# Edge attributes loaded from the input by tile numbers in place of staged gathers

### Which function is being tuned?

```python
s = x_l[src] + x_r[dst] + (e_attr @ W_e.T).reshape(-1, HEADS, DIMS)
alpha = jnp.einsum('ehc,hc->eh', jax.nn.leaky_relu(s, NEG_SLOPE), att)
amax = jax.ops.segment_max(alpha, dst, num_segments=n)
ex = jnp.exp(alpha - amax[dst])
denom = jax.ops.segment_sum(ex, dst, num_segments=n)
out = jax.ops.segment_sum((ex / (denom[dst] + 1e-16))[..., None] * x_l[src], dst, num_segments=n)
# loop_attr: the mean of edge_attr over each dst, the attribute of the self loops
```

### What does the change do?

Staging is taken out: the scratch arrays `eat_d` and `ea_d`, the gathers, the stores and their set-up. The tile numbers of the list go to a table in SBUF (`TP`), one word for a step: the first tile of one pair plus 1024 times the first tile of the other (a pair's two items are consecutive tiles). SyncE reads the word into registers for each load and issues two loads, of two tiles each, from the input.

```diff
+        TP = kept("g_tp", [1, ITEMS // IG], I32)
...
-                sp.dma_start(tl_d[0:ITEMS].rearrange("(c p) -> c p", p=128), turned[CH:2 * CH, :]).then_inc(s["i_stored"], 16)
+                sp.dma_start(tl_d.rearrange("(c p) -> c p", p=128), turned[CH:2 * CH, :]).then_inc(s["i_tl_d"], 16)
...
+                sp.wait_ge(s["i_tl_d"], 16)
+                sp.dma_start(TI[0:1, :], tl_d.unsqueeze(0)).then_inc(s["i_tl"], 16)
...
-                        p.indirect_dma_start(out=eaT[:, :], out_offset=None, in_=g["eaT"], in_offset=at).then_inc(s["i_ea"], 16)
-                        p.indirect_dma_start(out=ea[:, :], out_offset=None, in_=g["ea"], in_offset=at).then_inc(s["i_ea"], 16)
...
-                        a.dma_start(eat_d[0:128, :], eaT[:, :]).then_inc(s["i_ea_out"], 16)
-                        a.dma_start(ea_d[0:128, :], ea[:, :]).then_inc(s["i_ea_out"], 16)
...
+                def tiles_packed():
+                    v.wait_ge(s["i_tl"], 16)
+                    then(v.tensor_copy(tf[:, :, :], TI[:, :].rearrange("p (n i j) -> p n i j", i=2, j=2)[:, :, :, 0]))
+                    then(v.tensor_scalar(tf[:, :, 1], tf[:, :, 1], 1024.0, None, ALU.mult))
+                    then(v.tensor_tensor(tf[:, :, 0], tf[:, :, 0], tf[:, :, 1], ALU.add))
+                    v.tensor_copy(TP[:, :], tf[:, :, 0])
...
-                    def attributes_of(base, c, k):
-                        sp.dma_start(LT[WN:128, k, :, :], eat_d[four(base, c), :].rearrange("i (c e) -> c i e", c=ED)).then_inc(s[f"a_eat{k}"], 16)
+                    def tiles_of(base, c):
+                        at = base + c
+                        both = sp.value_load(TP[0:1, (slice(at, at + 1) if isinstance(at, int) else bass.ds(at, 1))], min_val=0, max_val=1024 * NTE + NTE)
+                        return [bass.ds(sp.snap(n).with_bounds(min_val=0, max_val=NTE), 2) for n in (both & 1023, both >> 10)]
+
+                    def attributes_of(tiles, k):
+                        for h, two in enumerate(tiles):
+                            sp.dma_start(LT[WN:128, k, 2 * h:2 * h + 2, :], g["eaT"][two, :].rearrange("i (c e) -> c i e", c=ED)).then_inc(s[f"a_eat{k}"], 16)
+
+                    def features_of(tiles, k):
+                        for h, two in enumerate(tiles):
+                            sp.dma_start(M[:, k, 2 * h:2 * h + 2, EA0:EA0 + ED], g["ea"][two, :].rearrange("i (e c) -> e i c", c=ED)).then_inc(s[f"b_ea{k}"], 16)
...
                     def slot(i, base, t):
-                        if exists(base, t, 0) and t == TILES_AT:
-                            wait(sp, "s_gathered", 32 * i, 0)
-                            sp.dma_start(TIX[:, :], tl_d[staged(i)].unsqueeze(1)).then_inc(s["s_tiles"], 16)
-                        elif exists(base, t, 0) and t == STORE_AT:
-                            sp.wait_ge(s["s_gathered"], 32 * i + 32)
-                            sp.dma_start(eat_d[staged(i), :], STG[:, 0, :]).then_inc(s["s_staged"], 16)
-                            sp.dma_start(ea_d[staged(i), :], STG[:, 1, :]).then_inc(s["s_staged"], 16)
-                        elif exists(base, t, 0) and t == RING - attributes_ahead:
-                            wait(sp, "s_staged", 32 * i, 0)
                         if exists(base, t, 0):
...
                             nodes_of(base, t + 2, t % 2)
+                            tiles = tiles_of(base, t + attributes_ahead)
                             wait(sp, "a_scored1", base, t - 2)
-                            attributes_of(base, t + attributes_ahead, (t + attributes_ahead) % LTS)
+                            sp.sem_inc(s["a_free"], 1)
+                            attributes_of(tiles, (t + attributes_ahead) % LTS)
...
                         if exists(base, t, -WEIGH):
+                            tiles = tiles_of(base, t - WEIGH)
                             wait(sp, "b_summed1", base, t - WEIGH - 1)
-                            sp.dma_start(M[:, t % 2, :, EA0:EA0 + ED], ea_d[four(base, t - WEIGH), :].rearrange("i (e c) -> e i c", c=ED)).then_inc(s[f"b_ea{t % 2}"], 16)
+                            sp.sem_inc(s["b_free"], 1)
+                            features_of(tiles, t % 2)
...
-                        if t == GATHER_AT:
-                            p.wait_ge(s["s_tiles"], 16 * i + 16)
-                            wait(p, "s_staged", 32 * i, 0)
-                            p.sem_inc(s["a_seen"], 1)
-                            for n, a in enumerate((g["eaT"], g["ea"])):
-                                p.indirect_dma_start(out=STG[:, n, :], out_offset=None, in_=a,
-                                                     in_offset=bass.IndirectOffsetOnAxis(ap=TIX[:, 0:1], axis=0)).then_inc(s["s_gathered"], 16)
```

More of the change, by code:

```diff
@@ L48 @@
 ITEMS = 128 * CH
-RI = IG * RING
-STAGED = RI * (ROUNDS + 2)
 ZSLOTS = NT * D // (IG * GD)
@@ L809, in graph_attention @@
 def graph_attention(nc, s, zone, XS, ident, x, xn_d, g, sums_d, scratch, ln1, ln1_of, scale0):
-    key_d, dl_d, eat_d, ea_d, xl_d, wl_d, tl_d, breaks_d, any_d = (scratch[n] for n in ("key", "dl", "eat", "ea", "xl", "wl", "tl", "breaks", "any"))
+    key_d, dl_d, xl_d, wl_d, tl_d, breaks_d, any_d = (scratch[n] for n in ("key", "dl", "xl", "wl", "tl", "breaks", "any"))
     by_head = lambda a: a.rearrange("p (h d) -> p h d", h=GH)
@@ L870, in graph_attention @@
             WI = sb("i_wi", [1, ITEMS], I32)
+            TI = sb("i_ti", [1, ITEMS], I32)
             wf = sb("i_wf", [1, ITEMS // IG, 2])
+            tf = sb("i_tf", [1, ITEMS // IG, 2])
             src_i = sb("i_src_i", [128, CH, TE], I32)
@@ L879, in graph_attention @@
             anyb = sb("i_anyb", [128, 2, CH])
-            eaT = sb("i_eaT", [128, ED * TE])
-            ea = sb("i_ea", [128, ED * TE])
             edge = sb("i_edge", [1, 2])
-            beyond = sb("i_beyond", [1, STAGED - ITEMS], I32)
             anyT = sb("i_any_turned", [2 * CH, 128])
@@ L904, in _ @@
                 sp.dma_start(we[:, :], g["W_e_wide"]).then_inc(s["p_w_e"], 16)
-                sp.wait_ge(s["i_const"], 7)
+                sp.wait_ge(s["i_const"], 6)
                 sp.dma_start(key_d[0:1].unsqueeze(0), edge[0:1, 0:1]).then_inc(s["i_key_d"], 16)
                 sp.dma_start(key_d[ITEMS * TE + 1:ITEMS * TE + 2].unsqueeze(0), edge[0:1, 1:2]).then_inc(s["i_key_d"], 16)
-                sp.dma_start(tl_d[ITEMS:STAGED].unsqueeze(0), beyond[:, :]).then_inc(s["i_stored"], 16)
                 def xl_part(n):
@@ L941, in _ @@
                 sp.wait_ge(s["p_we"], 16)
-                sp.wait_ge(s["i_stored"], 16 * 6)
+                sp.wait_ge(s["i_stored"], 16 * 4)
                 sp.wait_ge(s["p_xl_d"], 16 * (NW // XW))
@@ L967, in _ @@
                         a.activation(XL[:, w, :], pP[0:WN, w % 4, 0:GD], ACT.Copy).then_inc(s["p_xl"], 1)
-                    if q == NG - 2:
-                        a.wait_ge(s["i_ea"], 32)
-                        a.dma_start(eat_d[0:128, :], eaT[:, :]).then_inc(s["i_ea_out"], 16)
-                        a.dma_start(ea_d[0:128, :], ea[:, :]).then_inc(s["i_ea_out"], 16)
                 for n in range(CH):
@@ L974, in _ @@
                     a.activation(DLX[:, n * 128:(n + 1) * 128], pX[(CH + n) % 2], ACT.Copy).then_inc(s["i_dl_out"], 1)
-                a.wait_ge(s["i_ea_out"], 32)
                 a.wait_ge(s["p_xn_d"], 32 * NG)
@@ L989, in _ @@
                 p.memset(one28[:, :], 1.0).then_inc(s["i_const"], 1)
-                p.memset(beyond[:, :], NTE).then_inc(s["i_const"], 1)
-                p.wait_ge(s["i_const"], 7)
+                p.wait_ge(s["i_const"], 6)
                 p.affine_select(out=upto[:, :], in_=one28[:, 0:NW], compare_op=ALU.is_ge, fill=0.0, base=0,
@@ L1009, in _ @@
                         rstd_of(3)
-                    elif k == 1:
-                        at = bass.IndirectOffsetOnAxis(ap=tile_i[:, 0:1], axis=0)
-                        p.indirect_dma_start(out=eaT[:, :], out_offset=None, in_=g["eaT"], in_offset=at).then_inc(s["i_ea"], 16)
-                        p.indirect_dma_start(out=ea[:, :], out_offset=None, in_=g["ea"], in_offset=at).then_inc(s["i_ea"], 16)
                     elif k == 2:
@@ L1138, in _ @@
                 v.wait_ge(s["i_ends"], 32)
-                v.wait_ge(s["i_const"], 7)
+                v.wait_ge(s["i_const"], 6)
                 v.tensor_scalar(below[:, 1, :], ends_i[:, 1, :], wbase[:, 0:1], None, ALU.is_lt)
@@ L1221, in between @@
                         v.tensor_tensor(ok[:, 0, :, :], ok[:, 0, :, :], dst_f[:, :, :], ALU.mult).then_inc(s["i_key"], 1)
+                    elif w == FLAGS - 2:
+                        tiles_packed()
                     elif w == FLAGS:
@@ L1272, in graph_attention @@
                 OH = sb("b_oh", [TE, 2, IG, WN])
-                TIX = sb("a_tix", [RI, 1], I32)
-                STG = sb("a_stage", [RI, 2, ED * TE])
                 node = sb("a_node", [128, 1])
@@ L1281, in graph_attention @@
                 block = c.enter_context(nc.Block())
```

(36 more changed lines are left out.)

### Where does the old version spend its time?

One profiled execution on the slowest core, in us unless ns is written; L12 is line 12 of the kernel. 1 busy time (PEld: TensorE's weight loads), 2 busy tenths in 40 slices (PEclk: granted clock), 3 DMA queues, 4 the chain that ended last, 5 costly groups with the idle time before them and its releaser, 6 DMA issues. The chain is left out here.

```text
span 3556.1 us, 50889 instructions
## 1 busy us (share of the span) xinstructions
PE 3082.4 (87%) x13644; PEld 2441.0 (69%) x13645; DVE 1828.4 (51%) x3687; ACT 1502.2 (42%) x4920; POOL 1193.9 (34%) x1148
## 2 busy tenths in 40 slices
PE   6688887888888888867899899989999989999989
PEld 4465565655566566546677777767777778888878
DVE  5666676666766667776443644553374434111002
ACT  2167677667667667764122212311231212222222
POOL 4556566556655666402210310030020001222210
PEclk9889999999999999988999999999999979999999
DMA  7556566566666655623111101000100041333341
GB/s 225 149 144 148 143 152 147 146 147 145 147 144 148 145 149 144 130 77 97 30 29 40 30 8 35 26 8 1 37 17 23 1 156 57 118 117 119 123 136 44
DMA packets 288628, 345.06 MB, mean 97 GB/s; under 512 B 155176, under 2 KB 213655, under 8 KB 284512
## 3 DMA queue, kind: packets, MB, share of 16 engines
q1 hardware_dynamic: 232813, 174.79, 18.6%
q0 software_dynamic: 53632, 157.89, 17.1%
q10 hardware_dynamic: 2064, 10.81, 1.0%
HBM read 298.03 MB, written 44.37 MB: 96 GB/s over the span
## 5 line engine op out<-in xcount | busy, mean ns | idle before, releaser
L1429 POOL DMA_INDIRECT a_g<-xl_d,a_ix x480 | 474.4, 988 | 284.4 <-issue 122.0
L1463 PE MATMUL b_pM<-b_m,b_oh 128*112 128x281 f32 x1680 | 501.8, 443 | 44.4 <-DVE g_acc L1603 35.4
L1558 ACT ACTIVATE b_m<-a_g,c_pcx 128x64 f32<-128x64 f32 x1856 | 458.1, 333 | 17.2 <-issue 17.1
L1463 PEld LDWEIGHTS b_pM<-b_m,b_oh 128*112 128x112 f32 x1680 | 317.8, 195 | 173.1 <-issue 89.5
L1429 POOL DMA_INDIRECT XS<-xl_d,a_ix x344 | 337.1, 980 | 210.2 <-issue 91.6
L1596 DVE SCALAR_TENSOR_TENSOR a_r<-a_pS,g_attx 128x528 f32<-128x528 f32 x420 | 288.2, 701 | 181.2 <-remote 87.7
L2248 ACT ACTIVATE f_hid<-f_pH,f_b 128x256 f32<-128x256 f32 (+3 forms) x360 | 162.4, 451 | 452.1 <-PE f_pH L2142 444.8
L125 POOL TENSOR_TENSOR m_rstd<-m_ve,m_mhalf 125x5 f32<-125x5 f32 x41 | 47.9, 1169 | 902.3 <-DVE m_ve L111 902.3
L1558 ACT ACTIVATE b_m<-XS,c_pcx 128x64 f32<-128x64 f32 x1424 | 349.3, 333 | 2.0 <-issue 1.8
L424 PE MATMUL m_pH<-m_h,m_w 128*128 128x312 f32 (+1 forms) x1280 | 341.9, 428 | 7.7 <-DVE m_h L572 7.7
L424 PEld LDWEIGHTS m_pH<-m_h,m_w 128*128 128x128 f32 x1280 | 242.9, 190 | 101.6 <-issue 9.8
(11 more groups left out here) (405 smaller groups left out, 4815.8 us busy)
## 6 DMA issues: line engine op xcount, KB each, us to landing
a_db<-dl_d SPq DMA_DIRECT2D x212, 224.0 KB
f_w<-in_ffn_W1p SPq DMA_DIRECT2D x32, 1024.0 KB
m_w<-in_mix_W SPq DMA_DIRECT2D x8, 1024.0 KB
f_w<-in_ffn_W2p SPq DMA_DIRECT2D x8, 1024.0 KB
a_g<-xl_d,a_ix POOLq DMA_INDIRECT x480
a_lt<-eat_d SPq DMA_DIRECT2D x214, 32.0 KB
eat_d<-a_stage SPq DMA_DIRECT2D x15, 448.0 KB
ea_d<-a_stage SPq DMA_DIRECT2D x15, 448.0 KB
```

The lines of the kernel that those rows point to most:

```text
L1429: p.indirect_dma_start(out=gathered(t)[:, j, :], out_offset=None, in_=xl_d, in_offset=bass.IndirectOffsetOnAxis(ap=IX[:, t // BSTEPS, n:n ...
L1463: ins = pe.matmul(pM[0:WN, h, 0:MW], OH[:, b, j, :], M[:, b, j, :], start=(j == 2 * h), stop=(j == 2 * h + 1))
L1558: ins = a.activation(m[:, j, part], gathered(ts)[:, j, part], ACT.Copy, scale=of[:, first + j, h, 0:1])
```

### What were the times without the change?

| what | before |
|---|---|
| time, median of 3 runs | 3559.06 us (3557.8 to 3568.44) |
| the profiled execution: time, span | 3557.86 us, 3556.1 us |
| edge loop, as the profile shows it | from about 110 to about 1520 us |
| busy share of the span | TensorE 87%, VectorE 51%, ScalarE 42%, GpSimd 34% |
| staging gathers on GpSimd (L1415) | 15 rounds, 0.91 and 0.93 us each to issue |
| granted TensorE clock, mean | 0.938 |

### What did the forecast say?

It took TensorE as the edge loop's busiest engine, with about a sixth of the loop open to better supply. Sum: 3559 - 37 (staging) + 5 (later loads) - 3 (set-up) = 3524 us, range 3470 to 3580.

### Faster or slower?

The edit cost 5.8% of the run time.

| what | after | before, on the same chip |
|---|---|---|
| time, median | 3764.32 us (3755.63 to 3784.51, 9 runs) | 3559.72 us (3548.36 to 3573.37, 10 runs) |
| ratio to before | 1.0578, 95% interval 1.0553 to 1.0602 | |
| span of the profiled execution | 3756.2 us | 3556.1 us |
| edge loop, first score to last sum | 107.7 to 1735.0 us | 110.3 to 1541.2 us |
| span behind the loop | 2021.2 us | 2014.9 us |

The kernel became slower by 5.8%, about 205 us. The last three lines, read from the start and end of TensorE's instructions in the traces, place it: the loop takes 196.4 us more of a span that is 200.1 us longer, 7.75 us a step where it was 6.81. (The loop of the kernel before ends at 1541.2 us, some 20 us later than the "about 1520" given above.)

The account below looks back on a forecast made before the run.

Parts of the forecast that it names:

- TensorE leaves about 1 us of each step open to better supply: Edge loop: TensorE busy 330.42 of 400 us, so near 1 us of each 6.7 us step is open to better supply.
- staging was worth 37 us: Edge loop: removing gathers, stores and index load saves 2.5 us in each of 15 rounds, 37 us.
- the set-up gets about 3 us shorter: Set-up: loses two 1 MB gathers and stores, gains a round trip and four small operations; 3 us off.
- two loads and two reads put 2.3 us a step on SyncE: Each step: two more transfers at about 0.57 us and two table reads guessed at as much, 2.3 us on SyncE.
- SyncE had the idle time for it: Edge loop: SyncE waited 239.8 us of 1,050 before the feature loads alone, 1.5 us a step, with more idle elsewhere.
- later loads lose 5 us: Edge loop: SyncE's added work makes loads later, counted as 5 us lost.
- The way to a slower kernel: SyncE's reads well over 0.6 us, features late: 0.3 us a step, 63 us, ending near 3585 us; slower by over 0.3%: 0.24.

Follow-up runs that it names:

- 24.3 instructions a step: The change with one of its two table reads a step left out, the score's attributes addressed by the step's number: 3666.86 us, ratio 1.0234.
- 29.1: The change without table reads, its two loads each addressed by the step's number, plus ten semaphore increments a step on SyncE: 3715.47 us, ratio 1.0374.

### Why was the prediction wrong?

It forecast 3524 us, in a range to 3580; the time was 3764.32 us. The main cause is that SyncE, which issues the loads, was given more work than fits into a step. With 29.6 instructions a step instead of 12.1 its own time (all but its waiting) went from 3.13 to 7.35 us a step, more than the 6.65 us of a step with staging out and SyncE waiting again, and the feature loads, which it issues last in a step, came late. With the same number and size of loads addressed by the step's number, without a read (so not the right tiles), the kernel took 3551.42 us (0.9924 of the kernel before); with ten increments a step put in where the reads had been it took 3715.47 us (1.0374), and nothing else was changed between these two.

- **That TensorE leaves about 1 us of each step open to better supply: tested only in part.** With staging out and one load of each kind, SyncE waits 3.28 us a step again; the step was 6.65 us instead of 6.81, and TensorE was busy 340.92 of 400 us instead of 330.42. The rest of that 1 us was not reached by any run.
- **That staging was worth 37 us: held, at the low end of what was measured.** With staging out and one load of each kind in its place the kernel took 0.9871 of the kernel before (0.9845 to 0.9898), 36 to 56 us, the shorter set-up included.
- **That the set-up gets about 3 us shorter: held.** The first score starts at 107.7 us instead of 110.3.
- **That two loads and two reads put 2.3 us a step on SyncE: this is the step that failed.** It took one back-to-back issue (0.57 us) as the price of each of the four; the own time grew by 4.2 us. Part of SyncE's time is hanging: instants of 0.60 to 0.83 us that one instruction, or one gap between two, lasts. Without them its time went from 1.92 to 2.46 us a step by the second loads, 0.27 us each, and to 4.15 us by the reads with their masks, shifts and checks, 0.85 us each (the longer return of SyncE's loop is in this, 0.17 us a step). Together that is 2.2 us, so the forecast 2.3 us met this part by luck: the loads were priced too high and the reads too low. The other 2.0 us is hanging, which went from 1.21 to 3.20 us a step and for which the prediction had no term. It rose to 3.32 us by the second loads without a read, and to 3.50 us by reads added to the kernel before, whose loads are single: either addition brings it, and both together bring no more.
- **That SyncE had the idle time for it: right for 2.3 us, not for 4.2.** It waited 3.68 us a step before, more than the 1.5 us of the single row that the prediction counted; but the sum of both additions was over it. Each alone was cheap: the second loads 20 us, two reads a step in the kernel before 47 us; both together cost about 250 us over the kernel with staging out and one load of each kind.
- **That later loads lose 5 us: about 250 us instead.** TensorE's waits for the features went from 0.9 to 354.7 us.
- **The way to a slower kernel was named rightly** (reads well over 0.6 us, late features), but priced at 0.3 us a step. It was 1.1 us (7.75 less 6.65).

"Perfetto Trace Analysis" of the Trainium skill, section "What 'DMA-bound' means", counts the issuing engine's sequencer among what a DMA-bound kernel can be bound on, and looks for a track that is solid with DMA slices. SyncE here is that bound, with 0.40 us of waiting in a step of 7.75; but the slices are not solid: of 1,050 us only 247.8 are DMA issues, the sum of their durations from 400 to 1450 us; register and semaphore instructions take another 370.8 us, and most of the rest are gaps between instructions, without a wait.

Between the kernel with two loads and no read and the change the hanging hardly differs (3.32 and 3.20 us a step), so the 234 us or so that the reads cost come from their instructions and the longer return, not from more hanging. What stays open is what makes the instructions hang, and why either addition more than doubles it. Issuing the feature loads from another engine was not tried.

### What carries over to other kernels?

Before giving an issuing engine more to do, add up all of its waiting in the loop (not its longest wait) and all of its instructions: a load addressed by data is a table load, checks, masks and shifts as well as the issue. Here a second load of each kind, which brought SyncE to 19.1 instructions a step, cost 20 us, and the two reads on top of it, at 29.6, about 234 us. Here a loss that showed as "waiting for a DMA" on the busiest engine was a late issue: the issuer's own waiting had almost vanished (3.68 to 0.40 us a step), and with the same loads issued without reads TensorE waited 31.0 us for them instead of 354.7.

### What did the runs show of the hardware?

SyncE's instructions of every common kind (register moves and arithmetic, semaphore increments, table loads, DMA issues) hung for about 0.7 us now and then, in the kernel before too. One line of after, the register moves ahead of its transposed loads (shortest, median, longest ns), 400 to 1450 us:

```profile
L1348 SPq MOVE a_lt<-in_gnn_eaT x274: 3/29/1377, 401.2 to 1447.1; - x137
```

In the change these instants make up 63% of SyncE's own time in instructions and gaps that start while packets of GpSimd's gathers are in flight, and 25% of it while none is; in the kernel before 51% and 21%, with two loads and no read 75% and 35%. That is a coincidence in time; what makes them was not tested.

The return of SyncE's loop (the gap behind its branch, once in each of 14 rounds) took 0.15 to 0.51 us before and 2.2 to 3.2 us after. With 24.3 instructions a step it was mostly under 0.75 us, with 29.1 mostly about 2.5. After, 70 more packets of instructions were fetched (115 against 45 on queue q14 of the page). "Runtime: NRT & Kernel Launch" of the Trainium skill, section "Instruction fetch mechanics", says that a taken branch whose target isn't in the window that the engine's small instruction store holds has to fetch it before it can go on. The trace agrees: one packet of that queue falls in each of the 14 returns, and none did in those of the kernel before; the returns take 38 us of SyncE's time in all, where they took 4 us.
